# Moving clears, casts and half of the expert search within a one-core gated attention and mixture-of-experts kernel

### What is the reference?

```python
x = x + tanh(g_xattn[0]) * xattn(layernorm(x), ctx_512)       # 16 heads, softmax over 64 keys
xf = layernorm(x)                                             # 1024 tokens x 128
logits = xf @ switch_w.T + switch_b                           # 8 experts
topw, sel = top_k(logits, 2);  topw = softmax(topw)
h = silu(xf @ gate_w[e].T) * (xf @ up_w[e].T)                 # F = 352
x = x + tanh(g_ffn[0]) * sum over the 2 chosen e of topw * (h @ down_w[e].T)
```

### What was edited?

Four parts. First, VectorE clears only the padding columns of `h` and one row of `xg`, and the padding of `w_raw` is cleared by GpSimd, with a semaphore of its own. Second, the casts of `lanes_b` and `below_b` go from VectorE to GpSimd, and the first half's router, best-two search and counts go to earlier places in VectorE's list: the search ahead of `residual(1)`, indices and counts ahead of the second half's router. Third, the casts of the last two experts' weights on ScalarE leave the attention loop and follow the first `x1T` copy; GpSimd's subtraction for them follows `ln2_rstd(0)` in two parts each. Fourth, on TensorE `ranks(0)` and `shares_by_lane()` go ahead of the scratch products next to them, of which there are now 6, 16 and 4; the cast of the experts to integers follows `pair_rows`.

```diff
-WARM = (8, 16, 10)
+WARM = (6, 16, 4)
...
# GpSimd
+            pool.wait_ge(mask_ready, 2)
+            pool.memset(w_raw[TAIL:P, :, 1, HEAD:ROW], 0.0).then_inc(w_pads_cleared, 1)
+            pool.wait_ge(w_pads_cleared, 1)
...
+            def lo_weights(e, parts=1):
                 pool.wait_ge(w_hi_ready, e + 1)
-                pool.tensor_tensor(w[:, e, 1], w_raw[:, e, 1], f32(w[:, e, 0]), ALU.subtract).then_inc(w_lo_ready, 1)
+                for n in range(parts):
+                    some = slice(n * ROW // parts, (n + 1) * ROW // parts)
+                    ins = pool.tensor_tensor(w[:, e, 1, some], w_raw[:, e, 1, some], f32(w[:, e, 0, some]), ALU.subtract)
+                ins.then_inc(w_lo_ready, 1)
...
-            for e in range(E):
+            pool.wait_ge(iotas_ready, 1)
+            pool.tensor_copy(lanes_b[:], iota_s[:]).then_inc(lanes_ready, 1)
+            pool.wait_ge(below_set, 1)
+            pool.tensor_copy(below_b[:], below[:]).then_inc(below_ready, 1)
+            for e in range(E - 2):
                 lo_weights(e)
...
-            for g in range(NG):
-                ln2_rstd(g)
+            ln2_rstd(0)
+            for e in range(E - 2, E):
+                lo_weights(e, 2)
+            ln2_rstd(1)
...
# ScalarE
-                if 1 <= j <= E:
+                if 1 <= j <= E - 2:
                     hi_weights(j - 1)
...
+            x1T_copy(0)
+            for e in range(E - 2, E):
+                hi_weights(e)
             act.activation(table_scrap[:], tanh_g[:], ACT.Silu)
-            x1T_copy(0)
-            x1T_copy(1)
             ln2(0)
             tanh_of_gap(0)
+            x1T_copy(1)
             ln2(1)
...
# VectorE
-            dve.memset(h[:], 0.0)
-            dve.memset(xg[:], 0.0)
-            dve.memset(w_raw[TAIL:P, :, 1, HEAD:ROW], 0.0)
+            dve.memset(h[:, :, FF:FP], 0.0)
+            dve.memset(xg[0:1, 0], 0.0)
...
-            dve.wait_ge(iotas_ready, 4)
-            dve.tensor_copy(lanes_b[:], iota_s[:]).then_inc(lanes_ready, 1)
-            dve.wait_ge(below_set, 1)
-            dve.tensor_copy(below_b[:], below[:]).then_inc(below_ready, 1)
...
             heads(NB - 1)
+            ln2_shift(0)
+            router(0)
+            highest(0)
             residual(1)
             ln2_statistics(1)
             ln2_moments(1)
-            ln2_shift(0)
-            router(0)
             logits_mean(1)
+            indices(0)
+            counts(0)
             ln2_shift(1)
             router(1)
-            top_two(0)
-            counts(0)
-            top_two(1)
+            highest(1)
+            indices(1)
             counts(1)
...
             pair_rows()
+            experts_as_integers()
             pair_shares()
...
# TensorE
             route(1)
+            ranks(0)
             keep_warm(WARM[0])
-            ranks(0)
             ranks(1)
...
+            shares_by_lane()
             keep_warm(WARM[2])
-            shares_by_lane()
```

More of the change, by code:

```diff
@@ L203, in build @@
         zeroed, ident_ready, mask_ready = sem("zeroed"), sem("ident_ready"), sem("mask_ready")
-        iotas_ready, below_set, lanes_ready, below_ready, pads_cleared = sem("iotas_ready"), sem("below_set"), sem("lanes_ready"), sem("below_ready"), sem("pads_cleared")
+        iotas_ready, below_set, lanes_ready, below_ready = sem("iotas_ready"), sem("below_set"), sem("lanes_ready"), sem("below_ready")
+        pads_cleared, w_pads_cleared = sem("pads_cleared"), sem("w_pads_cleared")
         exponent_ready, consts_ready = sem("exponent_ready"), sem("consts_ready")
@@ L336, in value_block @@
                                        pair_mask[:].unsqueeze(1).to_broadcast([P, Q, 2 * HD]), ALU.mult).then_inc(vblk_ready, 1)
-            def lo_weights(e):
+            def lo_weights(e, parts=1):
                 pool.wait_ge(w_hi_ready, e + 1)
-                pool.tensor_tensor(w[:, e, 1], w_raw[:, e, 1], f32(w[:, e, 0]), ALU.subtract).then_inc(w_lo_ready, 1)
+                for n in range(parts):
+                    some = slice(n * ROW // parts, (n + 1) * ROW // parts)
+                    ins = pool.tensor_tensor(w[:, e, 1, some], w_raw[:, e, 1, some], f32(w[:, e, 0, some]), ALU.subtract)
+                ins.then_inc(w_lo_ready, 1)
             ln_rstd(0)
@@ L429, in hi_weights @@
             def hi_weights(e):
-                act.wait_ge(pads_cleared, 1)
+                act.wait_ge(w_pads_cleared, 1)
                 act.wait_ge(w_loaded[e // PER_LOAD], 16)
@@ L617, in router, with highest @@
                                   swb[:].unsqueeze(1).to_broadcast([P, GT, E]), ALU.add).then_inc(logits_ready, 1)
-            def top_two(g):
+            def highest(g):
                 dve.wait_ge(logits_ready, g + 1)
@@ L625, in top_two, with indices @@
                 dve.tensor_tensor(gap[:, of_group(g)], top[:, of_group(g), 0], top[:, of_group(g), 1], ALU.subtract).then_inc(gap_ready, 1)
+            def indices(g):
                 for t in range(g * GT, (g + 1) * GT):
@@ L704, in experts_of_blocks, with experts_as_integers @@
                 dve.tensor_reduce(experts_f[:], passed[:], AX.X, ALU.add).then_inc(experts_f_ready, 1)
+            def experts_as_integers():
                 dve.wait_ge(experts_f_ready, 1)
```

### What does the profiler show before the change?

The page is one execution under the profiler, slowest core; times in us unless marked ns, Lnnn a source line. Parts: engine busy times, 40 slices in busy tenths (PEclk is TensorE's granted clock), DMA queues, the critical chain, the costliest instruction groups (busy, mean ns, idle before and its releaser), DMA issues.

```text
span 142.0 us, 2461 instructions
## 1 busy us (share of the span) xinstructions
PE 107.3 (76%) x753; PEld 86.1 (61%) x753; DVE 104.0 (73%) x294; ACT 62.5 (44%) x127; POOL 78.6 (55%) x90
## 2 busy tenths in 40 slices
PE   5648999798976635969329799999999999982000
PEld 5434426364755423847227789999999999972000
DVE  6886679999969967689970477887788788762053
ACT  3112249988979603520000455565655556440000
POOL 4063960868686922000047777777777877787000
PEclk9975589999999995556986999999999999999555
DMA  4899950000000000450001222121221122111293
GB/s 108 162 297 356 332 189 0 5 0 0 0 0 7 0 0 0 143 152 3 0 9 53 55 55 55 51 46 39 59 43 37 46 48 42 37 41 32 60 273 111
DMA packets 10878, 10.46 MB, mean 74 GB/s; under 512 B 1902, under 2 KB 9203, under 8 KB 10866
## 3 DMA queue, kind: packets, MB, share of 16 engines
q1 hardware_dynamic: 8146, 7.09, 16.9%
q0 software_dynamic: 1472, 2.56, 7.6%
q10 hardware_dynamic: 1248, 0.66, 1.7%
HBM read 7.68 MB, written 3.08 MB: 76 GB/s over the span
## 4 chain that ended last, share of the span: by engine, by line
PE 49%; DVE 24%; ACT 10%; issue 8%; DMA 4%; POOL 2%; ACTq 1%; POOLq 0%; DVEq 0%
PE banks L1055 5%; PE banks L1046 5%; PE banks L1048 5%; PE banks L1067 5%; PE banks L1047 5%; ACT probsT L426 4%; PE banks L911 4%; PE banks L1069 4%; DMA y_pairs<-y_rows 3%; PE banks L879 3%; PE banks L948 3%; DVE rden L576 2%; ACT w L433 2%; PE banks L1031 2%; DVE in_lane L667 2%
## 5 line engine op out<-in xcount | busy, mean ns | idle before, releaser
L375 POOL DMA_INDIRECT xg<-x_rows,rows x23 | 22.3, 970 | 22.4 <-DVE rows L710 15.7
L379 POOL DMA_INDIRECT y_rows<-y,rows x23 | 23.0, 1000 | 7.0 <-issue 5.8
L340 POOL TENSOR_TENSOR w<-w_raw,w 128x1088 fp32r<-128x1088 f32 x8 | 20.0, 2506 | 9.3 <-ACT w L433 9.3
L796 DVE SCALAR_TENSOR_TENSOR h<-silu,share,banks 128x352 f32<-128x352 f32 x23 | 13.3, 579 | 6.1 <-ACT silu L485 6.1
L1046 PE MATMUL banks<-w,xg_hi 128*128 x46 | 16.8, 364 | 0.8 <-DVE xg_lo L791 0.8
L801 DVE TENSOR_TENSOR h_lo<-banks,h_hi 128x384 fp32r<-128x384 f32 x23 | 12.8, 557 | 5.3 <-ACT h_hi L489 5.3
L481 ACT CAST xg_hi<-banks 128x128 fp32r<-128x128 f32 x23 | 6.0, 267 | 22.7 <-PE banks L1031 22.5
L948 PE MATMUL banks<-w 128*128 128x512 f32 x34 | 13.2, 560 | 2.6 <-issue 2.6
L489 ACT CAST h_hi<-banks 128x384 fp32r<-128x384 f32 x23 | 11.1, 481 | 9.2 <-PE banks L1055 9.2
L1048 PE MATMUL banks<-w,xg_lo 128*128 x46 | 15.0, 325 | 0.0
L1047 PE MATMUL banks<-w,xg_hi 128*128 x46 | 14.8, 323 | 0.0
(11 more groups left out here) (149 smaller groups left out, 222.0 us busy)
## 6 DMA issues: line engine op xcount, KB each, us to landing
w_raw<-experts_w SPq DMA_DIRECT2D x4, 960.0 KB, 8.9
x_rows<-xn SPq DMA_DIRECT2D x4, 256.0 KB, 2.6
y_pairs<-y_rows SPq DMA_DIRECT2D x4, 128.0 KB, 3.2
y_pairs<-y_rows ACTq DMA_DIRECT2D x4, 128.0 KB, 3.7
out<-x SPq DMA_DIRECT2D x4, 128.0 KB, 1.8
w_raw<-experts_tail SPq DMA_DIRECT2D x4, 96.0 KB, 8.8
xg<-x_rows,rows POOLq DMA_INDIRECT x23, 2.7
y_rows<-y,rows POOLq DMA_INDIRECT x23, 2.3
```

Source lines behind the costliest of these rows:

```text
L340: pool.tensor_tensor(w[:, e, 1], w_raw[:, e, 1], f32(w[:, e, 0]), ALU.subtract).then_inc(w_lo_ready, 1)
L375: pool.indirect_dma_start(xg[:, b % GATHERED], None, x2_rows, bass.IndirectOffsetOnAxis(rows[:, b:b + 1], 0)).then_inc(gathered[b % GATHER ...
L379: pool.indirect_dma_start(y_rows, bass.IndirectOffsetOnAxis(rows[:, b:b + 1], 0), y[:, b % SCATTERED], None, bounds_check=PAIRS_ALL - 1, o ...
L796: dve.scalar_tensor_tensor(h[:, b % 2, 0:FF], silu[:, b % 2], share[:, b:b + 1], banks[:, GU_BANK + 2 * (b % 2) + 1, 0:FF], ALU.mult, ALU. ...
```

### How fast was the old version?

| What | us |
|---|---|
| Median of three runs (lowest to highest) | 144.92 (144.72 to 145.41) |
| Profiled execution, its own time | 143.87 |
| Span of its trace | 142.0 |
| Busy: TensorE products, VectorE, GpSimd, ScalarE | 107.3, 104.0, 78.6, 62.5 |
| Loads of x: first two, median from issue to landing; third | 2.6; 3.6 |
| Indirect gathers and scatters on GpSimd, 23 each | 22.3 and 23.0 busy |

### What did the forecast say?

One chain from x to the row numbers bounds the kernel up to the first gather, then GpSimd's indirect DMAs do. Gains 3.3 + 3.2 + 2.0 = 8.5 us off 144.92 give 136.4, adjusted to 136.2 us, range 133.8 to 139.0.

### What happened to the run time?

Run time went down by 6.1%.

The changed kernel takes 136.76 us (median of 4 runs, 135.66 to 137.93) against 145.16 us (144.72 to 145.77) before: a ratio of 0.9393, 95% interval 0.9288 to 0.9499. The profiled execution took 135.66 us, with a span of 133.8 us against 142.0.

A forecast was written before the change was run, and what follows sets the result against it.

The forecast's parts named there:

- Start: Before the first gather: smaller VectorE clears let x's statistics begin some 2.5 us earlier, normalisation take 0.60 not 1.33; 3.3 us.
- a remark of "one or two us": TensorE's shorter idle stretch: a clock that stays high could add one or two us of gain, outside the 8.5 us sum.
- End of attention: Last values' product to reciprocal: without below_b's cast about 2.3 us earlier, product 0.9 us earlier by one weight cast; 3.2 us.
- The hold that came back: VectorE's small operations: GpSimd holding them up could take one us, a remark outside the 8.5 us sum.
- Search: Between the halves' maxima: first half's search and counts, 2.08 us, go into waits for TensorE (1.4 and 2.3 us); 2.0 us.
- The end follows the first gather: From first gather on: GpSimd's 46 indirect DMAs set the pace; the end moves equally, TensorE's reordering gives only unneeded slack.

### Why was the prediction right in its time, and which of its steps were not?

The forecast was 136.2 us, 133.8 to 139.0; measured were 136.76 us. One term was too small by 2.0 us, one loss of 2.1 us and one of 0.6 us were not in the sum, and most of one term of the right size had the wrong cause. The errors nearly cancel, so that the total came out this close is in part luck.

**Start: forecast 3.3 us, measured 5.3.** The mechanism held: with less to clear, VectorE takes the statistics of x at 3.23 instead of 5.88 us, as soon as x has landed, and the normalisation takes 0.60 instead of 1.33 us. The step was mis-sized because only VectorE's share was in the sum, and TensorE's clock was left to a remark of "one or two us". Before, TensorE idles from 5.96 to 9.09 us and then runs at a granted clock of 0.50 until about 18 us; in the changed kernel it has work in that stretch and the clock stays at 1.00, so that the products that make the values take 1.09 us instead of 1.97 and the first scores 1.13 instead of 2.08. Work from 5.28 us on did not always bring the full rate, though: in one execution without GpSimd's subtraction for the last two experts and in one with the two casts put back on VectorE, both without an idle stretch there (TensorE busy for the whole 3.80 us from 5.20 to 9.00), the same products took 1.97 and 2.08 us. Two runs show the cause. With the clears put back on VectorE the idle stretch and the 0.50 returned, the first weighted values (the first product of probabilities with values) came at 26.46 us again, 26.51 before and 21.19 in the changed kernel, and the kernel took 141.36 us, with a span of 139.6 us against 133.8. With only twelve further scratch transposes in the kernel before, which kept the full rate for a part of that stretch (1.09 us for the products that make the values, from 9.46 us), the first weighted values came at 25.30 us and the kernel took 143.49 us instead of 144.91.

**End of attention: forecast 3.2 us, measured 3.3, but the cause named for most of it was wrong.** The prediction gave 0.9 us of it to one of ScalarE's weight casts that no longer stands ahead of a copy; that held, as the last batch's product now ends 6.69 instead of 7.69 us behind the start of the third batch's. For the other 2.3 us it said that the cast of `below_b` held VectorE for 2.50 us and that taking it off VectorE frees the reciprocal, which follows that product by 0.06 instead of 2.32 us. The cast itself costs 0.22 us. It was held by GpSimd's subtraction for the last experts, which ran from 44.61 to 49.60 us beside it. Timeline of GpSimd in the kernel before.

```profile
44.61 4.99 POOL L340 TENSOR_TENSOR w<-w_raw,w 128x1088 fp32r<-128x1088 f32 x2 [1.26 <-ACT w L433]
```

With the two casts put back on VectorE in the changed kernel the reciprocal started at the same distance behind the third batch's product, 6.74 against 6.75 us, and still waited 0.58 us for its own. With only the last two experts' casts and subtractions moved, in the kernel before and with the casts left on VectorE, the time fell from 145.27 to 141.72 us, and the way from the first weighted values to the last reciprocal from 23.40 to 20.13 us, which is what it takes in the changed kernel. The move of VectorE's casts brought nothing here; the move of the last two experts' cast and subtraction brought all of it.

**The hold that came back: not in the sum, measured 2.1 us lost.** The step said that the first half's search fits into the wait for the second projection (1.4 us), and a remark allowed that GpSimd, holding VectorE's small operations up, could take one us. The subtraction now runs from 41.24 to 46.45 us, beside exactly this search: `scaled` took 1.19 and `logits` 1.25 us instead of 0.19, and the second residual started 5.71 us behind the reciprocal instead of 3.62. Without that subtraction both took 0.19 us and the kernel 134.45 us, and the residual started 4.39 us behind the reciprocal although TensorE made its projection at half rate (2.08 us instead of 1.16); `centred`, just ahead of them in the list and with one input from PSUM, took 0.18 us even beside it. The held operations `mean_rstd` (0.43 us instead of 0.15), `scaled` and `logits` end at 43.88, 45.21 and 46.50 us, each within 0.1 us of the end of one of the four equal parts of 1.30 us (43.85, 45.15 and 46.45 us, worked out from 41.24 and 5.21 in all). Why it held these and not `centred` no run shows.

**Search: forecast 2.0 us, measured 1.95.** From the second residual to the first half's lanes it takes 7.34 us instead of 9.29. The indices and counts lie in the wait for the second logits (VectorE still idles 0.54 us before `centred`), so this step was right; it was not undone in a run of its own.

**The end follows the first gather: nearly, 0.6 us lost.** The step said that GpSimd's pace sets the end and that what TensorE does between row numbers and first block is slack. The first gather came 8.56 us earlier, the last scatter 7.98. In the changed kernel TensorE ran its first two blocks at a granted clock of 0.53 (69.70 to 74.00 us); VectorE's last sum is ready at 121.92 us, and the last two scatters began 0.56 and 0.54 us behind the one before instead of 0.30. With ten scratch products behind the shares instead of four the first block ran at 1.00 but started 2.2 us later: the last two scatters began 0.53 and 0.60 us behind the one before, and the kernel took 136.80 us, its shorter runs some 0.7 us above the changed kernel's shorter ones. So the slack has an end. It held where the first block followed the row numbers by 6.7 us at the full rate (without the subtraction, and with the two casts put back on VectorE) and by 7.9 us (the kernel before); 6.8 us at half rate (the changed kernel) and 8.9 us at the full rate (ten scratch products) used it up. The two runs at 6.7 us have the same four scratch products as the changed kernel, so the number of products alone does not settle the clock of the first block; what does stays open.

**The main cause** of the shorter time, 8.4 us in the medians and 8.2 in the spans of the profiled executions, is thus the start: with less for VectorE to clear, the first weighted values come 5.3 us earlier, because x is normalised sooner and because in this execution TensorE keeps its full rate where it idled and then ran at half clock before. Added to this are 3.3 us from moving the last two experts' work out of the end of attention and 1.95 us from the search, less 2.1 us, which the moved subtraction takes back, and 0.6 us at the end. TensorE's half clock behind the row numbers lasted two of the 23 blocks.

**What stays open.** The changed kernel's four runs lie at two places 2 us apart, and only one of the shorter two has a trace. Two executions of kernels with the same start, the one without the subtraction and the one with the two casts put back, suggest what differs, which is not shown for the longer two themselves: TensorE's key product at 5.28 us takes 1.22 instead of 0.79 us, the products behind it take nearly twice as long (1.97 instead of 1.09 us for those that make the values), and the first weighted values start at 23.1 and 23.95 us instead of 21.19. With this slower start the gain up to that point is 3.4 and 2.6 us, close to the 3.3 us that the prediction worked out for VectorE alone. Why TensorE keeps its rate in one execution and not in the next is not known.

### What carries over to other kernels?

A long operation of one engine that ended no chain still held the small ones of another here (1.19 and 1.25 us instead of 0.19), so before moving a slow instruction elsewhere, look at its duration where nothing runs beside it: 0.22 and 2.50 us for the same cast say that the neighbour has to move, and the next place of the neighbour has to be looked at in the same way. When work ahead of TensorE's first products gets shorter, price the products at the clock they will then have, from rows at either level (here 1.09 or 1.97 us for the same sixteen), not at the durations of the old trace. Where the runs of a kernel lie at two places, compare distances between two points of one trace rather than totals: with the two casts put back on VectorE the kernel looked 1.3 us slower in the median, and they cost nothing.

### What did the runs show of the hardware?

The granted clock in the records did not always tell TensorE's rate. In the run without the subtraction the stretch from 5.2 to 13 us is recorded at 1.00, while its products took exactly what they took before at 0.50 (1.97 and 2.08 us). Busy time by stretch of that run (after the length: TensorE, its weight loads, VectorE, ScalarE, GpSimd, then granted clock, DMA share and GB/s), and TensorE's timeline in it.

```profile
5.20:9.00 3.80, 3.80 (x22) 2.41 (x21) 2.98 (x19) 0.75 (x2) 1.95 (x3) 1.00 0.89 295
9.00:13.00 4.00, 3.53 (x10) 1.30 (x9) 1.90 (x8) 0.96 (x3) 2.53 (x5) 1.00 1.05 357
```

```profile
7.06 1.97 PE L866 MATMUL banks<-wkv,ctxT_sb 64*64 64x128 f32 x16
...
10.65 2.08 PE L897 MATMUL banks<-k_blk,qT 64*128 64x512 f32 x4 [0.47 <-ACT qT L423]
```

So the rate is to be read from the durations of products of one shape (1.97 here, 1.09 in the changed kernel's profiled execution).

A scatter that had to wait for its data began later behind it than the queue's own distance: the last sum ended at 121.92 us and its scatter began at 122.69, 0.77 us later, while scatters whose data was ready followed one another at 0.30 us. In the kernel with ten scratch products and in the one with the clears back on VectorE the last scatter began 0.78 us behind the last sum.
